# Attention: the first pair of score chunks is summed by ScalarE during the maximum pass

**Profiler page.** The page is one execution under the profiler, slowest core; times in us unless marked ns, Lnnn a source line. Parts: engine busy times, 40 slices in busy tenths (PEclk is TensorE's granted clock), DMA queues, the critical chain, the costliest instruction groups (busy, mean ns, idle before and its releaser), DMA issues. The chain is left out here.

```text
span 4744.7 us, 79438 instructions
## 1 busy us (share of the span) xinstructions
PE 4521.3 (95%) x23064; PEld 2709.0 (57%) x23064; DVE 3173.3 (67%) x5606; ACT 2399.2 (51%) x4818; POOL 3345.3 (71%) x1734
## 2 busy tenths in 40 slices
PE   6879999999999999999999999999999858999898
PEld 4546666665666666656666666566666423333476
DVE  4468887788788878877887888788778453222122
ACT  1326666666666656656666666566666540000111
POOL 1339998898889889988988898899889706600011
PEclk9979999999999999999999999999999979999999
DMA  4221111100010001001000100010010033111464
GB/s 156 79 80 41 44 42 28 37 22 22 20 41 22 21 21 40 22 22 37 21 22 20 41 22 22 19 40 23 20 37 23 15 104 108 36 35 35 164 191 100
DMA packets 194158, 224.85 MB, mean 47 GB/s; under 512 B 100221, under 2 KB 100221, under 8 KB 193216
## 3 DMA queue, kind: packets, MB, share of 16 engines
q1 hardware_dynamic: 177296, 195.10, 13.8%
q0 software_dynamic: 14848, 17.12, 1.6%
q10 hardware_dynamic: 1584, 7.47, 0.4%
HBM read 124.31 MB, written 86.07 MB: 44 GB/s over the span
## 5 line engine op out<-in xcount | busy, mean ns | idle before, releaser
L587 POOL TENSOR_TENSOR pool_sum<-pool_sum,probs 128x1024 f32<-128x1024 f32 x1152 | 2755.8, 2392 | 245.3 <-ACT probs L635 152.9
L740 DVE TENSOR_REDUCE chunk_max<-ps_max 128x1 f32<-128x512 f32 x4096 | 2508.2, 681 | 577.4 <-PE ps_max L649 576.3
L635 ACT ACTIVATE probs<-ps_s 128x512 f32<-128x512 f32 x4096 | 2066.4, 624 | 603.8 <-PE ps_s L656 603.5
L656 PE MATMUL ps_s<-q_ext,k_ext 98*128 98x512 f32 x4096 | 1706.8, 417 | 17.3 <-issue 15.9
L649 PE MATMUL ps_max<-k_ext,q_ext 96*128 96x512 f32 x4096 | 1649.1, 405 | 14.4 <-DVE chunk_max L740 9.5
L649 PEld LDWEIGHTS ps_max<-k_ext,q_ext 96*128 96x128 f32 x4096 | 1267.5, 309 | 169.5 <-DVE chunk_max L740 27.8
L656 PEld LDWEIGHTS ps_s<-q_ext,k_ext 98*128 98x128 f32 x4096 | 777.4, 190 | 472.9 <-issue 450.7
L664 PE MATMUL ps_acc<-probs,v_ext 128*32 128x512 f32 x8192 | 990.7, 601 | 1.0 <-ACT probs L635 1.0
L664 PEld LDWEIGHTS ps_acc<-probs,v_ext 128*32 128x32 f32 x8192 | 214.5, 109 | 441.3 <-issue 440.0
L587 POOL TENSOR_TENSOR pool_sum<-probs 128x1024 f32<-128x1024 f32 x128 | 304.2, 2377 | 177.6 <-ACT probs L635 177.3
L677 PE MATMUL ps_s<-probs,v_ext 128*32 128x512 f32 x2560 | 351.3, 592 | 0.7 <-POOL pool_sum L587 0.7
(11 more groups left out here) (173 smaller groups left out, 2516.8 us busy)
## 6 DMA issues: line engine op xcount, KB each, us to landing
acc_parts<-acc_copy SPq DMA_DIRECT2D x512, 64.0 KB, 2.0
q_ext<-q_part SPq DMA_DIRECT2D x384, 64.0 KB, 1.9
q_part<-early SPq DMA_DIRECT2D x16, 1024.0 KB, 5.6
wg<-in_L_ffn_w_gate_dram SPq DMA_DIRECT2D x16, 704.0 KB, 5.3
wu<-in_L_ffn_w_up_dram SPq DMA_DIRECT2D x16, 704.0 KB, 7.7
x_row<-x SPq DMA_DIRECT2D x34, 256.0 KB, 2.6
xg<-blank SPq DMA_DIRECT2D x16, 529.0 KB, 3.2
slot_rows<-xg SPq DMA_DIRECT2D x16, 529.0 KB, 3.9
```

The costliest lines, as they stand in the source:

```text
L587: pool.tensor_tensor(pool_sum[n][:, :], before[:, :], probs[i][:, :], ALU.add).then_inc(pool_step, 1)
L635: act.activation(probs[j][:, m * BLK:(m + 1) * BLK], ps_s[:, place_of(kt, first), :], ACT.Exp, scale=SCALE).then_inc(exp_done, 1)
L656: pe.matmul(ps_s[:, place_of(kt, first), :], k_ext[:, kt * P:(kt + 1) * P], q_ext[v][:, :], start=True, stop=True).then_inc(s_done, 1)
L740: ve.tensor_reduce(chunk_max[n][:, i // CHUNKS, i % CHUNKS:i % CHUNKS + 1], ps_max[:, i % 4, :], AX.X, ALU.max).then_inc(max_done, 1)
```

**Old kernel.**

- time, median of 3 runs: 4751.12 us (4749.62 to 9082.75)
- profiled execution: its time, its span: 4746.4 us, 4744.7 us
- TensorE busy: 4521.3 us (95%)
- GpSimd busy: 3345.3 us (71%)
- VectorE busy: 3173.3 us (67%)
- ScalarE busy: 2399.2 us (51%)
- maximum products, x4096, busy: 1649.1 us
- score products, x4096, busy: 1706.8 us
- weighing products, x8192, busy: 990.7 us
- sums on TensorE over `probs`, x2560, busy: 351.3 us

**Reference program.**

```python
q = q * cos + _rotate_half(q) * sin
k = k * cos + _rotate_half(k) * sin
scores = jnp.matmul(q, jnp.swapaxes(k, -1, -2)) * hd ** (-0.5)
attn = jax.nn.softmax(scores, axis=-1)
out = jnp.matmul(attn, v)
out = out.transpose(0, 2, 1, 3).reshape(B, T, E)
return out @ w_out
```

**Change tried.** ScalarE now takes over the sum of the first two chunks of keys (1024 of 4096). While those chunks of a query group lie in banks 0 and 1 of `ps_max`, it takes the exponential of both in one instruction with a running sum, with the pair's own maximum as bias. A factor, the exponential of that maximum less the whole one, scales the sum afterwards. The pair's maximum is one 1024-wide reduction on VectorE. GpSimd's additions run over the pairs 4 to 14, TensorE's over the last two key tiles and GpSimd's halves. The maximum products run eight steps ahead instead of seven and stand ahead of the score in each half step, and the visit with the sums moves from step 5 to step 9. GpSimd also takes the product with the inverse sums, and the merging on VectorE is cut into quarters with two buffers.

```diff
-LEAD = 7
+LEAD = 8
-SUM_VISIT = 5
+SUM_VISIT = 9
-POOL_PAIRS = 11
+POOL_FIRST = 4
+POOL_LAST = 14
+POOL_STEPS = POOL_LAST - POOL_FIRST
+REDUCES = 28
+POOL_SCALES = 5
-MERGES = {(0, 5): (0, 1), (0, 9): (2,), (1, 5): (3,)}
+MERGES = {(0, 5): (0,), (0, 9): (1,), (0, 13): (2,), (1, 1): (4,), (1, 5): (3,)}
...
 # GpSimd, unit()
+                if v == 0 and not (early and turn == 0):
+                    scale_first(b * TURNS + turn - 1, (turn - 1) % 2, not (early and turn < 3))
+                for i in range(1, POOL_STEPS + 1):
+                    pool.wait_ge(exp_done, event(u, 2 * (POOL_FIRST + i) + 1, first) + 1)
                     if i >= 2:
+                        pool.wait_ge(pool_step, u * POOL_STEPS + i - 1)
+                    before = probs[POOL_FIRST] if i == 1 else pool_sum[n]
+                    pool.tensor_tensor(pool_sum[n][:, :], before[:, :], probs[POOL_FIRST + i][:, :], ALU.add).then_inc(pool_step, 1)
+                    if i == POOL_SCALES and v == 1 and not (early and turn == 0):
+                        scale(b * TURNS + turn - 1, (turn - 1) % TURNS, b * TPB if turn == 1 and not early else None)
...
 # ScalarE
+            def sum_first(u, n, t, moved):
+                act.wait_ge(max_done, u * REDUCES + t * (CHUNKS - 1) + 1)
+                act.activation(first_bias[t % 2][:, :], chunk_max[n][:, t, 0:1], ACT.Copy, scale=-SCALE).then_inc(bias_ready, 1)
+                if moved is not None:
+                    act.wait_ge(first_moved[n], 32 * moved)
+                act.wait_ge(bias_ready, u * TPB + t + 1)
+                act.activation(unused[:, :], ps_max[:, 0:2, :].rearrange("p a n -> p (a n)"), ACT.Exp, bias=first_bias[t % 2][:, :],
+                               scale=SCALE, accum_out=first_sum[n][:, t:t + 1]).then_inc(first_summed, 1)
+
+            def find_factor(u, n):
+                act.wait_ge(below_ready, u + 1)
+                act.activation(factor[n][:, :], below[n][:, :], ACT.Exp, scale=SCALE).then_inc(factor_ready, 1)
...
+                    if j == PAIRS - LEAD + 1 and not (last and s == H - 1):
+                        find_factor(u + 1, 1 - n)
...
+                    if j % GP == VISIT and not (last and s + ahead >= H):
+                        w, m = s + ahead, (n + ahead) % 2
...
+                        sum_first(u + ahead, m, jj // GP, moved)
...
 # TensorE
+            def free_bank(u, i):
+                if 0 <= (i - 4) % CHUNKS < 2:
+                    pe.wait_ge(first_summed, u * TPB + (i - 4) // CHUNKS + 1)
+                else:
+                    pe.wait_ge(max_done, u * REDUCES + reduced(i - 4))
...
-                pe.wait_ge(pool_step, (u + 1) * (POOL_PAIRS - 1))
-                halves = [probs[kt // 2][:, (kt % 2) * BLK:(kt % 2 + 1) * BLK] for kt in range(2 * POOL_PAIRS, KT)]
+                pe.wait_ge(pool_step, (u + 1) * POOL_STEPS)
+                halves = [probs[kt // 2][:, (kt % 2) * BLK:(kt % 2 + 1) * BLK] for kt in range(2 * POOL_LAST + 2, KT)]
...
-                    score(u, v, 2 * j, first)
...
                     for m in range(2):
-                        if m:
-                            score(u, v, 2 * j + 1, first)
                         if maxima:
...
-                            pe.wait_ge(max_done, (u + 1) * KT + 2 * (j + LEAD) + m - 3)
+                            free_bank(u + ahead, 2 * jj + m)
                             max_product((v + ahead) % HPI, 2 * jj + m)
+                        score(u, v, 2 * j + m, first)
...
 # VectorE
+                t, part = i // CHUNKS, i % CHUNKS
+                if part < 2:
+                    ve.tensor_reduce(chunk_max[n][:, t, 0:1], ps_max[:, 0:2, :].rearrange("p a n -> p (a n)"), AX.X, ALU.max).then_inc(max_done, 1)
+                else:
+                    ve.tensor_reduce(chunk_max[n][:, t, part - 1:part], ps_max[:, i % 4, :], AX.X, ALU.max).then_inc(max_done, 1)
```

More of the change, by code:

```diff
@@ L50 @@
 VISIT = 1
-SUM_VISIT = 5
+SUM_VISIT = 9
 SUM_AT = 2 * (SUM_VISIT + 1)
 O_STEP = 3
-POOL_PAIRS = 11
+COUNT_STEP = 5
+POOL_FIRST = 4
[3 more added lines that the diff above has]
+POOL_SCALES = 5
 O_UNITS = (2, 3, 4, 5)
@@ L434, in attention_phase @@
         q_ext = [sb(f"q_ext{n}", [QX, BLK], F32R) for n in range(HPI)]
-        chunk_max = [sb(f"chunk_max{n}", [P, TPB, CHUNKS]) for n in range(2)]
-        neg_pair = sb("neg_pair", [P, TPB, 2])
+        chunk_max = [sb(f"chunk_max{n}", [P, TPB, CHUNKS - 1]) for n in range(2)]
+        neg_parts = sb("neg_parts", [P, TPB, 3])
+        below = [sb(f"below{n}", [P, TPB]) for n in range(2)]
+        factor = [sb(f"factor{n}", [P, TPB]) for n in range(2)]
+        first_sum = [sb(f"first_sum{n}", [P, TPB]) for n in range(2)]
+        first_bias = [sb(f"first_bias{n}", [P, 1]) for n in range(2)]
+        unused = sb("unused", [P, 2 * BLK])
         max_parts = [sb(f"max_parts{n}", [P, 2, TPB], F32R) for n in range(2)]
@@ L441, in attention_phase @@
         sum_copy = [sb(f"sum_copy{n}", [P, BLK]) for n in range(2)]
-        acc_parts = sb("acc_parts", [P, 4, BLK])
-        sum_parts = sb("sum_parts", [P, 4, BLK // HD])
+        acc_parts = [sb(f"acc_parts{n}", [P, 4, BLK]) for n in range(2)]
+        sum_parts = [sb(f"sum_parts{n}", [P, 5, BLK // HD]) for n in range(2)]
+        first_parts = [sb(f"first_parts{n}", [P, 2, BLK // HD]) for n in range(2)]
         weighed = sb("weighed", [P, BLK])
@@ L466, in attention_phase @@
         inv_stored, inv_spread = sem("inv_stored"), sem("inv_spread")
+        bias_ready, first_summed, below_ready, factor_ready = (sem(n) for n in ("bias_ready", "first_summed", "below_ready", "factor_ready"))
+        first_moved, first_scaled = [sem(f"first_moved{n}") for n in range(2)], sem("first_scaled")
         o_done, x2_ready, vstep = sem("o_done"), sem("x2_ready"), sem("vstep2")
@@ L491, in tail_sum_event, with reduced @@
             return UNITS * EVENTS - 1
+        def reduced(i):
+            return i + 1 if i < 0 else i // CHUNKS * (CHUNKS - 1) + max(1, i % CHUNKS)
         SUM_PLACE = (RING - 1 + SUM_AT) % RING
@@ L535, in spread_inverses, with move_acc, move_sums, move_first @@
                     sp.dma_start(inv_sum[v * HD:(v + 1) * HD, :], inv_rows[v:v + 1, :].broadcast_to([HD, BLK])).then_inc(inv_spread, 16)
-            def finish(u, v, n, copied_sums):
+            def move_acc(u, v, n, g):
                 sp.wait_ge(acc_copied, u + 1)
-                move(acc_copy[n], acc_parts, v, HD, acc_moved[n])
+                move(acc_copy[n], acc_parts[g], v, HD, acc_moved[n])
+            def move_sums(v, n, g, copied_sums):
                 sp.wait_ge(exp_done, copied_sums)
-                move(sum_copy[n], sum_parts, v, 1, sum_moved[n])
+                move(sum_copy[n], sum_parts[g], v, 1, sum_moved[n])
+            def move_first(u, v, n, g):
+                sp.wait_ge(factor_ready, u + 1)
+                for k, src in enumerate((first_sum[n], factor[n])):
+                    sp.dma_start(first_parts[g][v * HD:(v + 1) * HD, k, :], src[:, :]).then_inc(first_moved[n], 16)
             def unit(b, s, first, last):
@@ L550, in unit @@
                         load_queries(u + HPI - 1, before)
-                    finish(u - 1, before, 1 - n, sum_event(u - 1) + 1)
+                    turn_before = (s - 1) // HPI % 2
+                    move_acc(u - 1, before, 1 - n, turn_before)
+                if v == 1 and not (isinstance(u, int) and u == 1):
+                    spread_inverses(b * TURNS + s // HPI)
                 if not (last and s == H - 1):
                     place_maxima(u + 1, (v + 1) % HPI, 1 - n)
-                if v == 0 and not (isinstance(u, int) and u == 0):
-                    spread_inverses(b * TURNS + s // HPI)
+                    move_first(u + 1, (v + 1) % HPI, 1 - n, (s + 1) // HPI % 2)
+                if not first:
+                    move_sums(before, 1 - n, turn_before, sum_event(u - 1) + 1)
                 if isinstance(b, int) and b == 0:
@@ L566, in _ @@
             place_maxima(0, 0, 0)
+            move_first(0, 0, 0, 0)
             sp.dma_start(x_in[:, :, :], x_tiles[:, 0:TPB, :]).then_inc(xin_loaded, 16)
@@ L570, in _ @@
             by_blocks(sp, unit)
-            finish(UNITS - 1, HPI - 1, (UNITS - 1) % 2, tail_sum_event() + 1)
+            move_acc(UNITS - 1, HPI - 1, 1, (TURNS - 1) % 2)
+            move_sums(HPI - 1, 1, (TURNS - 1) % 2, tail_sum_event() + 1)
             spread_inverses(NB * TURNS)
@@ L579, in _, with scale_first, scale @@
         def _(pool):
-            def unit(b, s, first, last):
-                u, n = b * H + s, s % 2
-                for i in range(1, POOL_PAIRS):
-                    pool.wait_ge(exp_done, event(u, 2 * i + 1, first) + 1)
-                    if i >= 2:
-                        pool.wait_ge(pool_step, u * (POOL_PAIRS - 1) + i - 1)
-                    before = probs[0] if i == 1 else pool_sum[n]
-                    pool.tensor_tensor(pool_sum[n][:, :], before[:, :], probs[i][:, :], ALU.add).then_inc(pool_step, 1)
```

(97 more changed lines are left out.)

**Estimate beforehand.** The prediction took TensorE to bound attention: 4751 us, less 229 for removed sums, plus 173 for stalls behind visits and 10 for the phase's start and end, gives 4705 us, range 4600 to 4790.

**After the run.** The kernel needs nearly the same time, 0.31% less.

The changed kernel takes 4735.83 us (median; 4729.56 to 4737.77) against 4750.37 us before. The ratio is 0.9969, 95% interval 0.9955 to 0.9982: faster by 0.3%, some 15 us.

The account below looks back on a forecast made before the run.

Parts of the forecast that it names:

- the sign: Whole kernel: faster, from 4751 to 4705 us; chances 0.31 faster by over 2%, 0.60 within 2%.
- TensorE bounds attention: Attention phase: TensorE is the limit, 95% busy, nine tenths or more in nearly every slice.
- The removal: TensorE's sums at the visit: 16 of 24 products go, saving 1.79 us a unit, 229 us in all.
- the size of the stall: TensorE behind visits, waiting for ScalarE's pair sum: 0.45 us at three of four, 1.35 us a unit, 173 us.
- ScalarE's chain: After a stream's last score: bias 0.2 us, 1024-wide exponential about 1.0 us, bank released near 2308.7.
- the case for slower: Reading out the sum lengthens ScalarE's step; the stall becomes 0.8 us, giving 4840 us; chance 0.09 of over 2% slower.
- Start and end of the phase: Ends of attention: some 10 us more, since GpSimd's additions begin four pairs later.
- The net: Whole kernel: 4751 less 229 plus 173 plus 10 gives 4705 us.
- The floor from GpSimd: GpSimd's additions in attention: six in 15.03 us make 25.05 us a unit, so at best some 200 us won.

**Why the prediction had the sign but not the size.**

The main cause: the change took some 1.7 us of sums from TensorE in each unit (one head of one query block, 128 in all), and TensorE lost nearly all of it again at the four visits of the unit, the stops in the stream of maximum and score products at which it weighs `probs`. The larger part of the loss is a wait for ScalarE: behind a visit the first maximum product writes a bank that ScalarE is still summing. The way past a plain visit, one without the sums, grew from 2.51 to 2.99 us, of which 0.35 us is this wait: 134 of the 200 us lost in all. The other 0.13 us is the weight load of the maximum product, which now stands first. With the same work in another order of banks, so that this product does not wait, the kernel took 4607.4 us instead of 4735.8; with the score put ahead of the maximum product again, which brings the plain visit back to 2.52 us, it took 4591.95.

- **That TensorE bounds attention** was right. With eight of twelve key tiles left out of its sums and nothing added, the kernel before fell from 4749 to 4600.5 us.
- **The removal, put at 1.79 us a unit and 229 us**, was read slightly too high: the way past the visit with the sums, up to the first product behind it, shrank by 1.73 us (4.76 to 3.03 us), 221 us. The prediction took the span of the 24 products by themselves, and not the difference of two visits.
- **The step that failed is the size of the stall**, the time that TensorE loses behind the visits: 0.45 us at three visits of a unit and none at the fourth, 173 us. Its place and mechanism were right. Three visits grew by 0.48 us. At the fourth the remaining sums do cover the wait: its 3.03 us are the same as in the kernel before with its sums merely shortened. They do not cover the weight load: the first product there takes 0.62 us instead of 0.50, 0.12 us more. 3 x 0.48 + 0.12 = 1.56 us, 200 us in all.
- **ScalarE's chain**, from the last score of a stream to the release of the bank, came out by errors that cancel, which is luck. The exponential of 1024 took 1.11 us, not 1.0; the bias 0.25 us on average, not 0.2; and a reading out of 0.19 us, which the sum left out and only the case for slower mentioned, comes on top. In return, the bias starts 0.2 us and the reading out 0.1 us before the instruction ahead of it ends. The release came 2.09 us after the end of the stream's last score; the prediction had 2.05.
- **Start and end of the phase, put at 10 us**: some 20 us. The first unit's copy came 17.3 us later, 14 of them within attention, and the stretch from the last copy to the closing projection grew by 6.0 us.
- **The net** carries these errors: 229 less 173 less 10 gave 46 us won, and the measured terms give 221 less 200 less 20, near nothing. Up to 10 us more, which the prediction did not have, came from VectorE: the units that hold its merges took 26.1 us before against 25.8 to 26.0 for the others, and 25.75 against 25.6 to 25.7 after. The sum was a small difference of two large terms, off by 8 and 27 us, with the ends off by 10, and all three to the same side; the forecast of 45 us was three times the measured 15.
- **The floor from GpSimd** (six additions in 15.03 us, so 25.05 us a unit and at best some 200 us won) was too high, and 27.0 less 25.05 us in 128 units would be 250 us, not 200. With the score first again, units took 24.3 to 24.5 us for long stretches. GpSimd's additions went at 2.45 us there (four in 9.78), 24.5 us for ten, and TensorE waited for its sums 15 times, 25.6 us in all. Whether GpSimd holds the units of that kernel, no run separates.

The eighth step by which the maximum products run ahead is itself a loss in this arrangement: with seven steps, as before the change, and all else kept, the kernel took 4682.19 us. There VectorE's reduction of the pair that ScalarE sums ends later, yet two pairs of products stand between the visit and the product that must wait.

The Trainium skill (ScalarE: Activation LUTs, section What ACT_TABLE_LOAD costs) gives an activation with a one-column bias about 280 ns and 0.833 ns for each element, and one with immediate operands 186 ns in place of the 280. Estimated from these figures, that is 1133 ns at 1024 elements and 612 ns at 512. The trace agrees with both to within 2%: 1114 ns for the sum of a pair, and 616 ns for a score's exponential.

**What to carry to other kernels.**

Work that is moved to an engine with idle time is free only if the bounding engine doesn't need its result, or its buffer, sooner than it did; here the same work cost 128 us more or less depending on which of four banks the next product writes. Where a gain and a new wait are of one size, draw both as one way through the stretch, from the last instruction ahead of it to the second behind it, since the difference of two such ways holds the uncovered weight loads too. And before a long visit is shortened, look for what it hid: with TensorE's sums cut and nothing else changed, the units that hold VectorE's 4 us of merges took 26.1 us as before, while the others fell to 24.1.

**What the runs showed of the hardware.**

A running sum on ScalarE is read out by an instruction of its own, 0.19 us for 128x1, 512 times, and what waited for the sum went on only behind it. A copy of one column takes 0.25 us on average, nearly a quarter of the 1.11 us of a 1024-wide exponential; in the kernel with seven steps ahead, where ScalarE idles before it, it takes 0.20 us. The first maximum product behind a visit shows 0.62 us instead of 0.40, with the wait for ScalarE and, in the other order of banks, without it, as its weight load of 0.31 us starts only with it; a score in that place shows 0.50 us, with a weight load of 0.19. ScalarE's 706 us of added work left the single instructions as long as they were: in the middle of the run (1000 to 3000 us) a score's exponential went from 626 to 620 ns, and a GpSimd addition from 2393 to 2384.
